# Attention's step table: where normalisation, transposition, projection, the maxima's transposition and the second score pass stand

**Profile.** How to read it: one execution, slowest core, us unless ns; L and a number is a source line. 1 busy time by engine, 2 the same in 40 slices (tenths; PEclk the granted TensorE clock), 3 DMA queues, 4 the chain that set the end, 5 groups by cost and what they waited for, 6 DMA issues and landing times. The chain is left out here.

```text
span 1992.3 us, 39305 instructions
## 1 busy us (share of the span) xinstructions
PE 1734.2 (87%) x12560; PEld 1176.3 (59%) x12560; DVE 1188.6 (60%) x2841; ACT 665.4 (33%) x1330; POOL 571.7 (29%) x1075
## 2 busy tenths in 40 slices
PE   2687888899999979999979888983899999799999
PEld 1455555566666646766745655662566666467766
DVE  3555555677777724344358888872677777344442
ACT  1244444445455542122112222220255455321121
POOL 3111111232322202222145555544232322122221
PEclk9688888999999989999967787675699999799999
DMA  5433343332322300000000000001233322000000
GB/s 166 117 99 99 108 111 105 99 88 79 88 80 83 87 8 1 1 0 0 0 0 1 0 0 0 0 0 32 77 86 81 85 80 79 1 6 11 5 11 11
DMA packets 105513, 98.93 MB, mean 50 GB/s; under 512 B 41241, under 2 KB 90137, under 8 KB 105148
## 3 DMA queue, kind: packets, MB, share of 16 engines
q1 hardware_dynamic: 75820, 90.08, 16.2%
q10 hardware_dynamic: 29584, 7.47, 1.8%
HBM read 69.06 MB, written 27.26 MB: 48 GB/s over the span
## 5 line engine op out<-in xcount | busy, mean ns | idle before, releaser
L548 ACT ACTIVATE PR<-bank 128x512 f32<-128x512 f32 x576 | 341.6, 596 | 373.9 <-PE bank L650 239.0
L382 DVE TENSOR_REDUCE NM<-bank 128x2 f32<-128x512 f32 x384 | 257.7, 684 | 56.5 <-PE bank L650 55.1
L646 PE MATMUL bank<-w_c_masks,w_c_identb 128*128 128x256 bf16 x768 | 219.0, 285 | 32.4 <-DMA q_tile<-NMT 22.6
L1066 PE MATMUL bank<-w_e_w,q_tile 128*128 128x128 f32 x2048 | 245.7, 278 | 0.0
L1066 PEld LDWEIGHTS bank<-w_e_w,q_tile 128*128 128x128 f32 x2048 | 233.5, 192 | 14.5 <-issue 14.5
L1041 PE MATMUL bank<-HT,w_e_w 128*128 128x512 f32 x512 | 233.2, 604 | 0.0
L1053 ACT ACTIVATE q_tile<-bank,w_e_b 128x512 f32<-128x512 f32 x128 | 87.9, 687 | 384.6 <-PE bank L1041 384.6
L1089 POOL TENSOR_TENSOR X<-X,YE 128x512 f32 (+1 forms) x64 | 81.0, 1266 | 372.7 <-DVE YE L1078 372.7
L1078 DVE TENSOR_TENSOR YE<-bank,OH 128x512 f32<-128x512 f32 x64 | 44.3, 692 | 221.4 <-PE bank L1066 221.4
L714 PE MATMUL bank<-PR,VP 128*32 128x256 f32 (+1 forms) x3072 | 169.8, 340 | 1.4 <-ACT PR L548 1.4
L653 PE MATMUL bank<-w_c_masks,w_c_identb 128*128 128x512 bf16 x384 | 154.1, 401 | 18.3 <-DVE NM L382 18.3
(11 more groups left out here) (185 smaller groups left out, 2892.9 us busy)
## 6 DMA issues: line engine op xcount, KB each, us to landing
q_tile<-q_dram SPq DMA_DIRECT2D x96, 288.0 KB
k_tile<-k_dram SPq DMA_DIRECT2D x288, 96.0 KB
q_dram<-parts SPq DMA_DIRECT2D x144, 64.0 KB, 2.0
k_dram<-parts SPq DMA_DIRECT2D x144, 64.0 KB, 2.0
a_dram<-QKVG ACTq DMA_DIRECT2D x16, 384.0 KB, 4.9
RT<-a_dram SPq DMA_DIRECT2D x48, 128.0 KB, 2.6
w_e_w<-e_w SPq DMA_DIRECT2D x2, 1024.0 KB, 5.9
out<-X SPq DMA_DIRECT2D x8, 256.0 KB, 2.3
```

What stands on the lines that cost most here:

```text
L382: dve.tensor_reduce(NM[:, b.m, h:h + 3:2, 1], src[:, :].rearrange("p (h k) -> p h k", h=2), AX.X, ALU.max, negate=True).then_inc(S["score_ ...
L548: act.activation(PR[:, u % PR_RING, :], bank[ST_BANK[u % 2]][:, :], ACT.Exp, scale=SCALE).then_inc(S["exps_done"], 1)
L646: pe.matmul(dst[:, :].rearrange("p (h t) -> p h t", h=2)[:, :, full * P:(full + 1) * P], identb[:, :], mask[:, 0:2, :], start=True, stop=F ...
L1066: mm = pe.matmul(dst[:, t * P:(t + 1) * P], HID[e % 2][:, i, t * P:(t + 1) * P], W["e_w2"][:, c * P:(c + 1) * P], start=False, stop=(i == ...
```

**Old kernel.**

- median of 3 runs: 1989.0 us (1983.72 to 1993.93)
- the profiled execution's own time: 1994.11 us
- span of its profile: 1992.3 us, mean granted TensorE clock 0.896
- busy over the span: PE 87%, PEld 59%, DVE 60%, ACT 33%, POOL 29%

**Task.**

```python
x = L0_attn_a_x                                   # (16, 256, 128)
x = x + attn_a(layernorm(x))                      # A: 16 heads of 8, causal softmax
x = x + ffn(layernorm(x))                         # F: below
x = x + attn_b(layernorm(x))                      # S: state-space mixer
x = x + ffn(layernorm(x))                         # F

def attn_a(x):
    x_proj = x @ Wqkv + bqkv
    q, k, v = (x_proj[:, :, i*C:(i+1)*C].reshape(B, 16, T, 8) for i in range(3))
    att = softmax(where(causal, q @ k.T / sqrt(8), -inf))
    y = transpose(att @ v, (0, 2, 1, 3)).reshape(B, T, C)
    return y @ Wproj + bproj

def ffn(x):                                       # per F layer
    x = x + mla_attention(rmsnorm(x, norm1_w))    # latent = layernorm(x @ Wdkv.T); k, v from it; rope on q, k
    return x + moe(rmsnorm(x, norm2_w))           # top-1 of 4 experts, all computed, one-hot mask
```

**Change tried.** In the table of kind A `norm`, `T` and `proj` go one unit later; in kind M `T`, `proj`, `hi0`, `split0`, `latnorm`, `pack00` and `latT` go one unit later, and `norm` stays. In both kinds the second score pass starts one unit later (`EX`), and `pv`, `y_copy`, `y_turn`, `y`, `y_T` and `project`, which are counted from it, go with it. `max_T` goes one unit earlier. Nothing that is computed changes.

```diff
-        PRELUDE = {"M": {"stats": 0, "norm": 3, "T": 4, "proj": 5, "hi0": 6, "split0": 7, "latnorm": 7,
-                         "pack00": 8, "latT": 8, "kv": 10, "hi1": 11, "split1": 11, "pack10": 12, "pack01": 12, "pack11": 12,
+        PRELUDE = {"M": {"stats": 0, "norm": 3, "T": 5, "proj": 6, "hi0": 7, "split0": 8, "latnorm": 8,
+                         "pack00": 9, "latT": 9, "kv": 10, "hi1": 11, "split1": 11, "pack10": 12, "pack01": 12, "pack11": 12,
                          "v": 14},
-                   "A": {"stats": 0, "norm": 1, "T": 2, "proj": 3, "a_in": 9, "order_v": 11, "hi0": 11,
+                   "A": {"stats": 0, "norm": 2, "T": 3, "proj": 4, "a_in": 9, "order_v": 11, "hi0": 11,
                          "split0": 11, "pack00": 12, "kv": 12, "hi1": 12, "split1": 12, "pack10": 13, "pack01": 13,
                          "pack11": 13, "v": 14}}
-        S_AT, EX, PV_LAG = 18, 35, 2
+        S_AT, EX, PV_LAG = 18, 36, 2
...
-            steps += [(last_s, "max", "max", 0), (last_s + 3, "max_T", "max_T", 0)]
+            steps += [(last_s, "max", "max", 0), (last_s + 2, "max_T", "max_T", 0)]
```

**Forecast.** TensorE was taken to set the pace in attention, except where its in-order queue stops; -17 -17 -13 -6 -17 +11 +3 = -56 us gave 1933 us, range 1905 to 1966.

**After the run.** Run time went up by 5.5%.

The changed kernel takes 2100.4 us (median of 3 runs, 2092.97 to 2101.93) against 1989.0 us: ratio 1.0551, interval [1.0493, 1.0609]. It is slower by 5.5%, where 1933 us and a gain were forecast.

A forecast was written before the change was run, and what follows sets the result against it.

The forecast's parts named there:

- The prediction's sum for kind M: Later attention layers: max-row waits of 2.8 us each and transposition waits of 8.6 us go (-6, -17), latent transposition costs +11.
- the latent transposition: Later attention layers: it comes one unit before its use, costing about 0.4 us in some 28 units, plus 11 us.
- longer drains: The drains become a unit longer, a cost of plus 3 us in the sum.
- Split just in time for its earlier transposition: The maxima, transposed a unit earlier, were to be split just in time; no time of its own in the sum.
- A gain of 47 us: First layer: max-row wait -17, XN wait from 35.0 to 18 us -17, projection at restored clock -13.
- the prediction's way to the slow side: First layer's DRAM round trip has a unit less; if each unit grows 1.5 us, 2010 us; slower given 0.06.

**Why the prediction was wrong.**

**The main cause.** The change made the kernel slower, 2100.4 us against 1989.0, because the move of the second score pass took the output step `y` (reciprocal and multiply on VectorE) from unit 2 to unit 3 of the slot, behind kind M's normalisation in VectorE's fixed order. There it waited for GpSimd's rstd chain (1.61 us), the normalisation (1.1 us) and a maximum (0.7 us), and TensorE stood for about 2.0 us per batch in front of the transposition of `y`'s output: 27.1 us in one attention layer and 23.7 us in the other. With `y` alone put ahead of the normalisation and the maximum in that unit, TensorE's order being the same, the kernel took 2000.4 us: 100 of the 111 us come back by that one place (ratio to the kernel before 1.0551 with the change, 1.0038 so). With the normalisation moved behind `y` instead, to unit 4, it took 2004.0 us.

**Why 51 us of waits cost 100 us.** The clock. Over the two layers of kind M (first projection to last) TensorE was busy for 534.5 us before, for 581.0 us in the changed kernel and for 532.7 us with `y` put ahead, for the same matmuls: with `y` ahead 48 us of busy time and 42 us of idle time came back. Inside these layers the clock was granted at 1.00 and 0.98 before, 0.91 and 0.87 in the changed kernel, and 0.97 to 0.99 with either cure. In stretches of 4 us between 400 and 600 us it was below full in none of 50 before, in 17 with the change and in 3 with `y` ahead; one fall, to 0.64 at 416 to 420 us, came right behind a wait for `y`'s output of 1.9 us, while a wait of 2.0 us at 509 to 512 us had none behind it. The Trainium skill, "TensorE: Matmul & The Clock Gate", section "HAM oscillation", tells of a kernel in which a wait for DMA lowers the clock again before every tile. This case agrees in kind, since the falls come back with the waits and go with them; its waits are for another engine, and no run here shows why some of them lower the clock and others don't.

**The step that failed.** The prediction's sum for kind M held what the moved steps win (8.6 us of waits in each of the two layers for the transposition of XN, 2.8 us for the row of the maxima) and one cost of its own, 11 us for the latent transposition (3 us for longer drains stood beside it). These gains came: both waits are gone in the layer at 400 to 760 us. It had no term for what the second pass drags along. `pv`, `y`, `y_T` and `project` are counted from it, and it looked only at the two ends of the waits that it wanted gone, not at which steps fall into one unit of an engine's queue afterwards. So a loss of 117 us in these two layers stood in no term. With the second pass moved alone on the kernel before, the time is 2038.3 us against 1992.9 us beside it.

**The maxima's transposition.** "Split just in time for its earlier transposition" held for TensorE in the changed kernel, 1.0 us of waiting in the first layer of kind M, though not with the moved prelude steps of kind M put back where they were (21.3 us there). It overlooked ScalarE, where the copy of the maxima and the issue of its DMA now stand in the unit of the first bf16 split. ScalarE stood idle for 1.06 us before that split, and TensorE waited for the normed latent, 17.0 and 20.7 us. With the maxima's transposition put back alone the kernel took 2090.4 us, 10 us less and within the noise, as the wait went to the next step, the latent's copy (10.5 and 8.6 us). That is the term forecast at 11 us for both layers; it measured 19 us once it showed. With this transposition put back and the normalisation of kind M behind `y`, the kernel took 1992.2 us, no difference from before.

**The first layer.** A gain of 47 us was forecast; 22 us came by its last projection, and 15 us are left at the first projection of the next layer (370.8 us instead of 385.6). Both waits that the sum named did shrink: the 17.0 us for the row of the maxima went, the wait for XN fell from 35.0 to 8.6 us, further than forecast, and the median projection matmul from 536 to 379 ns. The size was off, since other waits grew: those for V rose from 10.8 to 19.3 us, for the packed keys from 7.5 to 17.3 us, for the maxima on VectorE from 1.7 to 14.0 us. V and the keys come by the first layer's round trip through DRAM, the prediction's way to the slow side; it took back a share of the gain but did not turn it into a loss. With the second pass moved alone these two waits were 10.9 and 2.2 us, and with the changed kernel's maxima or kind M's prelude alone put back they were 18.4 and 13.9, and 18.7 and 20.7 us. That leaves the first layer's own later normalisation, transposition and projection as their cause, by elimination: no run put these back alone. The second pass alone already brought 15 of the 22 us.

**The rival, a squeezed prelude of kind M.** Another cause would have been that the change leaves kind M's transposition, projection and splits less room before the keys and values of the latent. With these steps put back where they were the kernel took 2097.8 us, the same as changed. TensorE then waited at the transpositions of XN (16.1 us) and of the maxima (21.3 us, behind GpSimd's split) instead.

**What stays open.** The parts don't add up. The second pass moved alone costs 45 us, the whole change 111 us, but the transposition of the maxima put back gives 10 us and the prelude of kind M 3 us, neither clear of noise. With the second pass moved alone TensorE hardly waits for `y`'s output (3.1 us) but for the normalised input (17.2 us, before 8.6), whose transposition stands ahead of that of `y` there; whether the place of `y` costs those 45 us was not tried. The wait for NM at the start of the slot (10 to 14 us per layer in all six kernels that were tried) comes with the moved second pass, since it is there with that move alone. That it is due to `pv` moving behind `kv` was not tried, nor was the changed kernel with the second pass alone put back.

**What to carry to other kernels.**

When one step of a software pipeline moves, list what is counted from it, and for each engine write down the queue of each unit before and after: look for a step whose output the bottleneck needs soon and which now stands behind one that waits for a slow chain on another engine. Ready work goes ahead of waiting work in a queue that is served in order. After such a cure the next wait often stands close behind, so judge a wait by taking it away, not by its sum in the profile.

**What the runs showed that was not expected.**

Waits of 27.1 and 23.7 us were worth 100 us when cured. In kind M the granted clock fell to 0.91 and 0.87 although TensorE was busy for 83% of the time; it was 0.98 and 0.96 in the kernel with the second pass alone moved, at 87% in both windows.
